# Normalized rows kept once by token, and small entries of token and gate in the experts' lists

### What does this kernel compute?

```python
x = x + xattn(layernorm(x), ctx)          # 16 heads of 16, width 256
h = layernorm(x)
xf = layernorm(h) * ln_g + ln_b           # 4096 x 256
scores, idx = top_k(xf @ router_w, 2)     # 8 experts
gate = softmax(scores)
# each expert: n = layernorm(xf) * g + b; x2 = clip(n @ W2 + b2, -20, 20)
#              hidden = clip((n @ W1 + b1) * x2 * sigmoid(x2)); clip(hidden @ Wo + bo)
out = sum over experts of gate_e * expert_e(xf)
x = x + out
```

### What does the change do?

The normalized rows are stored once, by token, with a plain transfer per pair. Lists hold entries of 8 bytes, a token number and a gate; they are filled with padding entries at the start, and GpSimd scatters entries into them (again 4 scatters a pair). A tile loads its entries (`load_info`) and GpSimd gathers the rows that they name, 128 rows per gather (`gather`). GpSimd's program in the expert phase is a gather for tile j and then the output scatter of tile j - 3; the gathers of tiles 0 and 1 stand in rounds 29 and 31. Cut to its core:

```diff
@@ -41,7 +41,7 @@
 
 WIDTH = 512
 ROW_HALF = 256
-Z_TOKEN, Z_G1, Z_G2, Z_FIRST, ZW = D, D + 1, D + 2, D + 3, D + 4
+ENTRY = 2
 CAP = TOKENS + ROW_HALF
 ROWS = TOKENS + ROW_HALF
 
@@ -166,10 +165,10 @@
     return c
 
 
-def pad_rows():
-
-    r = np.zeros((ROW_HALF, ZW), np.float32)
-    r[:, Z_TOKEN] = (TOKENS + np.arange(ROW_HALF)).astype(np.int32).view(np.float32)
+def pad_entries():
+
+    r = np.zeros((EXPERTS * CAP, ENTRY), np.float32)
+    r[:, 0] = (TOKENS + np.arange(EXPERTS * CAP) % ROW_HALF).astype(np.int32).view(np.float32)
     return r
 
 
...
-        z_rows = nc.dram_tensor("z_rows", [EXPERTS * CAP, ZW], F32, kind="Internal").ap()
+        z_rows = nc.dram_tensor("z_rows", [ROWS, D], F32, kind="Internal").ap()
+        lists = nc.dram_tensor("lists", [EXPERTS * CAP, ENTRY], F32, kind="Internal").ap()
...
-        is_first = sb("is_first", [P, 2, 4])
-        gate = [sb(f"gate{i}", [P, 4]) for i in range(4)]
-        token = [sb(f"token{i}", [P, 4], I32) for i in range(4)]
+        info = [sb(f"info{i}", [P, 4, ENTRY]) for i in range(4)]
...
-        z = [sb(f"z{i}", [P, 2, ZW]) for i in range(ZR)]
+        z = [sb(f"z{i}", [P, 2, D]) for i in range(ZR)]
+        entries = [sb(f"entries{i}", [P, 2, 2, ENTRY]) for i in range(ZR)]
...
@@ -487,8 +489,10 @@
                 load_x(i)
             e.wait_ge(zeros_ready, 1)
             for s in range(ROW_HALF // P):
-                e.dma_start(out[TOKENS + s * P:TOKENS + (s + 1) * P, :], zeros[:, :]).then_inc(
-                    f_dump, 16)
+                for rows_of in (out, z_rows):
+                    e.dma_start(rows_of[TOKENS + s * P:TOKENS + (s + 1) * P, :],
+                                zeros[:, :]).then_inc(f_dump, 16)
+            e.dma_start(lists, a["pad"]).then_inc(f_pad, 16)
 
             expert, row = {}, {}
             src_of = (a["W1"].rearrange("e (c p) n -> e p c n", p=P),
@@ -525,18 +529,28 @@
                     e.dma_start(raw[w][:, :, :], src.rearrange("e p c n -> (e p) c n")).then_inc(
                         f_raw[w], 16)
 
-            def load_rows(j):
-                if j >= 2:
-                    e.wait_ge(rows_t_mm, XBANK0[j - 1])
-                    e.wait_ge(gate_known, j - 1)
-                    e.wait_ge(token_kept, j - 1)
+            def load_info(j):
+
+                if j == 0:
+                    wait_stores(EARLY_TILES // 2)
+                if j == N_EARLY:
+                    wait_stores(PAIRS)
+                if j >= 4:
+                    e.wait_ge(f_scatter, 16 * SUB0[j - 3])
                 n = SUBS[j]
-                e.dma_start(zg[j % 2][:, 0:n, :], z_rows[bass.ds(row[j], n * P), :].rearrange(
-                    "(s p) d -> p s d", p=P)).then_inc(f_zg[j % 2], 16)
-
-            def wait_puts(upto):
-                for s, fl in enumerate(f_put):
-                    e.wait_ge(fl, puts(s, upto))
+                e.dma_start(info[j % 4][:, 0:n, :], lists[bass.ds(row[j], n * P), :].rearrange(
+                    "(p s) w -> p s w", p=P)).then_inc(f_info[j % 4], 16)
+
+            def wait_stores(upto):
+
+                for s in range(ZR):
+                    e.wait_ge(f_put[s], puts(s, upto))
+                    e.wait_ge(f_z[s], puts(s, upto) // 4)
+
+            def store_z(p):
+                e.wait_ge(z_made, 2 * p + 2)
+                e.dma_start(z_rows[2 * p * P:(2 * p + 2) * P, :].rearrange("(t q) d -> q t d", t=2),
+                            z[p % ZR][:, :, :]).then_inc(f_z[p % ZR], 16)
 
             for i in range(FIRST_ROUND, OVERLAP + 2):
                 nb = i // 2 + 1
@@ -553,40 +567,30 @@
                         load_ctx(nb + 2)
                 if i == EARLY_TILES + 9:
                     load_matrix(0, 0)
-                    wait_puts(EARLY_TILES // 2)
-                    load_rows(0)
+                    load_info(0)
                 if i == EARLY_TILES + 10:
                     load_matrix(0, 2)
-                    e.wait_ge(q_mm, BATCH)
-                    e.wait_ge(v_mm, BATCH)
                     load_expert(1)
-                    load_rows(1)
+                    load_info(1)
                 if 0 <= i - 2 < NT:
                     store_x1(i - 2)
                 if batch and i % 2 == 0:
                     store_values(nb)
                     spread_keys(nb)
+                if i % 2 == 0 and 0 <= i // 2 - 4 < PAIRS:
+                    store_z(i // 2 - 4)
 
             load_matrix(1, 1)
             load_matrix(1, 0)
-
-            def write_pads():
-                e.wait_ge(pads_known, 1)
-                for x in range(EXPERTS):
-                    first = e.value_load(pad_at[0:1, x:x + 1], min_val=0,
-                                         max_val=EXPERTS * CAP - ROW_HALF)
-                    e.dma_start(z_rows[bass.ds(first, ROW_HALF), :], a["pad"]).then_inc(f_pad, 16)
+            for p in range(OVERLAP // 2 - 3, PAIRS):
+                store_z(p)
 
             def tile(j, more=True):
 
-                if j == 3:
-                    write_pads()
+                if j == N_EARLY:
                     e.wait_ge(full_known, 1)
                 load_expert(j)
-                if j == 3:
-                    wait_puts(PAIRS)
-                    e.wait_ge(f_pad, 16 * EXPERTS)
-                load_rows(j)
+                load_info(j)
                 load_matrix(j - 1, 2)
                 load_matrix(j, 1)
                 load_matrix(j, 0)
@@ -597,8 +601,6 @@
                     e.wait_ge(fl, 16 * tiles)
                 for s, fl in enumerate(f_par):
                     e.wait_ge(fl, 32 * ((tiles - s + PR - 1) // PR))
-                for s, fl in enumerate(f_zg):
-                    e.wait_ge(fl, 16 * ((tiles - s + 1) // 2))
 
             for j in range(2, 4):
                 tile(j)
@@ -673,14 +675,15 @@
             def put_rows(p):
                 e.wait_ge(slot_made, p + 1)
                 e.wait_ge(g2_made, min(p, LATE_GATES) + 1)
-                e.wait_ge(marked, 2 * p + 2)
-                e.wait_ge(z_made, 2 * p + 2)
+                e.wait_ge(marked, p + 1)
+                if p == 0:
+                    e.wait_ge(f_pad, 16)
                 for t in range(2):
                     for k in range(2):
                         e.indirect_dma_start(
-                            out=z_rows, out_offset=bass.IndirectOffsetOnAxis(
+                            out=lists, out_offset=bass.IndirectOffsetOnAxis(
                                 ap=slot[:, 2 * p + t, k:k + 1], axis=0),
-                            in_=z[p % ZR][:, t, :], in_offset=None,
+                            in_=entries[p % ZR][:, t, k, :], in_offset=None,
                             bounds_check=EXPERTS * CAP - 1, oob_is_err=True).then_inc(
                                 f_put[p % ZR], 16)
 
@@ -695,44 +698,33 @@
             e.wait_ge(mv_ready, 1)
             e.wait_ge(f_const, 32)
 
-            def keep(j):
-                n, info = SUBS[j], zg[j % 2]
-                e.wait_ge(f_zg[j % 2], 16 * (j // 2 + 1))
-                e.wait_ge(f_par[j % PR], 32 * (j // PR + 1))
-                if j >= 4:
-                    e.wait_ge(f_scatter, 16 * SUB0[j - 3])
-                    e.wait_ge(y_scaled, SUB0[j - 3])
-                e.tensor_copy(token[j % 4][:, 0:n], info[:, 0:n, Z_TOKEN].bitcast(I32)).then_inc(
-                    token_kept, 1)
-                if j:
-                    e.wait_ge(gate_known, j)
-                e.tensor_scalar(is_first[:, 0, 0:n], info[:, 0:n, Z_FIRST],
-                                par[j % PR][:, X_E:X_E + 1], None, ALU.is_equal).then_inc(
-                                    first_found, 1)
-                e.tensor_scalar(is_first[:, 1, 0:n], info[:, 0:n, Z_FIRST],
-                                par[j % PR][:, X_E:X_E + 1], 1.0, ALU.is_equal,
-                                ALU.subtract).then_inc(first_found, 1)
-                e.wait_ge(first_found, 2 * j + 2)
-                for k, col in enumerate((Z_G1, Z_G2)):
-                    e.tensor_tensor(is_first[:, k, 0:n], is_first[:, k, 0:n], info[:, 0:n, col],
-                                    ALU.mult).then_inc(part_gates, 1)
-                e.wait_ge(part_gates, 2 * j + 2)
-                e.tensor_tensor(gate[j % 4][:, 0:n], is_first[:, 0, 0:n], is_first[:, 1, 0:n],
-                                ALU.subtract).then_inc(gate_known, 1)
+            def gather(j):
+                e.wait_ge(f_info[j % 4], 16 * (j // 4 + 1))
+                if j == 1:
+                    e.wait_ge(q_mm, BATCH)
+                    e.wait_ge(v_mm, BATCH)
+                if j >= 2:
+                    e.wait_ge(rows_t_mm, XBANK0[j - 1])
+                known = EARLY_TILES * P if j < N_EARLY else ROWS
+                for s in range(SUBS[j]):
+                    e.indirect_dma_start(
+                        out=zg[j % 2][:, s, :], out_offset=None, in_=z_rows[0:known, :],
+                        in_offset=bass.IndirectOffsetOnAxis(
```

(89 more changed lines are left out.)

### Where does the old version spend its time?

One profiled execution on the slowest core, in us unless ns is written; L12 is line 12 of the kernel. 1 busy time (PEld: TensorE's weight loads), 2 busy tenths in 40 slices (PEclk: granted clock), 3 DMA queues, 4 the chain that ended last, 5 costly groups with the idle time before them and its releaser, 6 DMA issues.

```text
span 999.5 us, 19448 instructions
## 1 busy us (share of the span) xinstructions
PE 936.0 (94%) x6368; PEld 831.7 (83%) x6368; DVE 791.7 (79%) x1770; ACT 682.6 (68%) x1347; POOL 423.8 (42%) x647
## 2 busy tenths in 40 slices
PE   4999999999989898999999999999999999999884
PEld 3788878878878787889888898989898989889883
DVE  2678888888986888788787888878888878787882
ACT  2667777677665766667676767767686777676761
POOL 4455576776774748123231506050424233140412
PEclk9999999999997999999999999999999999999998
DMA  6232333423362377346554556455555545555522
GB/s 149 42 63 48 71 77 74 101 63 79 76 173 88 127 246 200 107 128 168 164 148 155 129 186 143 156 126 190 133 155 151 177 129 159 153 124 185 158 57 23
DMA packets 131826, 126.95 MB, mean 127 GB/s; under 512 B 59825, under 2 KB 117121, under 8 KB 131585
## 3 DMA queue, kind: packets, MB, share of 16 engines
q1 hardware_dynamic: 118272, 107.60, 36.6%
q0 software_dynamic: 13440, 17.97, 10.2%
HBM read 99.26 MB, written 25.88 MB: 125 GB/s over the span
## 4 chain that ended last, share of the span: by engine, by line
PE 56%; DVE 15%; issue 9%; POOL 8%; ACT 7%; DMA 2%; SPq 1%; POOLq 0%; ACTq 0%; DVEq 0%
PE bank L1730 27%; PE bank L1760 14%; PE bank L1602 3%; DVE wl L1402 3%; PE bank L1542 2%; POOL z_rows L680 2%; PE bank L1579 2%; PE bank L1524 2%; ACT wh L912 2%; ACT yo L971 2%; DVE yo L1451 2%; POOL root L639 1%; POOL v_blocks L668 1%; DVE xl L1408 1%; PE bank L1709 1%
## 5 line engine op out<-in xcount | busy, mean ns | idle before, releaser
L733 POOL DMA_INDIRECT out_rows<-yo,token x72 | 127.7, 1773 | 420.6 <-ACT yo L971 406.0
L1730 PE MATMUL bank<-xh,wh 128*128 128x512 f32 (+1 forms) x768 | 265.1, 345 | 21.7 <-DVE hid L1433 16.0
L1730 PE MATMUL bank<-xl,wh 128*128 128x512 f32 (+1 forms) x768 | 260.0, 339 | 0.0
L1730 PE MATMUL bank<-xh,wl 128*128 128x512 f32 (+1 forms) x768 | 259.0, 337 | 0.0
L1402 DVE TENSOR_TENSOR wl<-raw,wh 128x1024 fp32r<-128x1024 f32 x144 | 173.6, 1220 | 27.8 <-ACT wh L912 27.4
L1730 PEld LDWEIGHTS bank<-xh,wh 128*128 128x128 f32 x768 | 146.5, 191 | 40.8 <-DVE hid L1433 19.8
L1760 PE MATMUL bank<-wh,hh 128*128 128x256 f32 x576 | 163.4, 284 | 1.8 <-DVE yo L1451 1.1
L1760 PE MATMUL bank<-wh,hl 128*128 128x256 f32 x576 | 163.0, 283 | 0.0
L1760 PE MATMUL bank<-wl,hh 128*128 128x256 f32 x576 | 162.9, 283 | 0.0
L1730 PEld LDWEIGHTS bank<-xh,wl 128*128 128x128 f32 x768 | 146.1, 190 | 16.2
L1730 PEld LDWEIGHTS bank<-xl,wh 128*128 128x128 f32 x768 | 146.7, 191 | 11.1
(11 more groups left out here) (166 smaller groups left out, 1848.9 us busy)
## 6 DMA issues: line engine op xcount, KB each, us to landing
raw<-in_W SPq DMA_DIRECT2D x48, 1024.0 KB, 5.0
raw<-in_Wo SPq DMA_DIRECT2D x24, 1024.0 KB, 6.1
shared<-z_rows SPq DMA_DIRECT2D x10, 520.0 KB, 5.0
xs<-in_x SPq DMA_DIRECT2D x32, 128.0 KB, 2.8
out_rows<-x SPq DMA_DIRECT2D x32, 128.0 KB, 2.3
bo_row<-in_bo SPq DMA_DIRECT2D x24, 128.0 KB, 3.9
zg<-z_rows SPq DMA_DIRECT2D x10, 260.0 KB, 3.6
k_blocks<-k_parts SPq DMA_DIRECT2D x128, 19.2 KB
```

The source lines that it names most:

```text
L733: e.indirect_dma_start(out=out, out_offset=bass.IndirectOffsetOnAxis(ap=token[j % 4][:, s:s + 1], axis=0), in_=yo[:, s, :], in_offset=None ...
L1730: mm = e.matmul(ps[:, h * cols:(h + 1) * cols], ws[j % 2][:, w, c, m * P:(m + 1) * P], xx[j % 2][:, c, 0:cols], start=(h == 0 and c == 0 a ...
```

### How long did it take before?

| | before |
|---|---|
| median of 3 runs | 1000.27 us |
| the profiled execution | 1001.59 us, span 999.5 us |
| TensorE matmul busy | 936.0 us (94%) |
| VectorE busy | 791.7 us (79%) |
| ScalarE busy | 682.6 us (68%) |
| GpSimd busy | 423.8 us (42%) |
| bytes moved by DMA | 126.95 MB, of which software queue 17.97 MB |

### What was expected?

The prediction took TensorE to set the time nearly everywhere, and summed 1000.3 + 2.4 (gathers delaying row work) - 0.5 (lighter ScalarE and DMA work) to about 1002 us, no real change; range 995 to 1009 us.

### Faster or slower?

Run time went up by 4.3%.

The changed kernel takes 1044.2 us (median of 10 runs, 1040.27 to 1049.46) against 1000.48 us before (10 runs, 997.15 to 1010.49): a ratio of 1.0431, with a 95% interval of 1.0396 to 1.0466. It is slower by 44 us where no change was forecast. The profiled execution took 1048.55 us, with a span of 1046.8 us; that is 47.3 us more than the 999.5 us of the profile before, and what follows splits these 47.3 us.

The account below looks back on a forecast made before the run.

Parts of the forecast that it names:

- TensorE sets the time: Nearly everywhere: TensorE is busy 94% of the span, so the change moves the time only on a chain TensorE waits for.
- the scatters cost GpSimd what they did: On GpSimd: scatters stay as many and keep their price, 0.98 us and 0.30 us between two.
- lighter DMA work: Half of the bytes scattered; with lighter ScalarE work it was to take back about 0.5 us.
- GpSimd idles most of the time and swallows the gathers: Expert phase: added gathers, four taking 5.1 us on GpSimd, fit into its idle time.
- the second group of gathers: Attention phase, near 320 us: four gathers take 5.1 us against 2.7 us of idle, pushing later work about 2.4 us on.
- nothing is lost at the end: Last tile: entries don't hold up the weight load, rows gathered by about 945 us are scaled only at 950.42 us; counted nothing.
- The strongest way to slower: Both gather groups delay the routing in full and the last tile's gather comes 2 us late: about 1010 us.

### Why was the prediction wrong?

The forecast was about 1002 us, no real change; the changed kernel took 1044.2 us.

The main cause is the writing of 8-byte entries side by side. A scatter of 128 entries puts those of one expert close together in its list, at places 8 bytes apart. Such a scatter lands in 4.9 us, and most transfers of the other queue that run beside it land 2 us and more later. GpSimd waits for the attention values and holds up the norms behind them; TensorE stalls (its matmuls waited 12.4 us in 5 waits in the 160 us from 130 us on, up to 2.8 us each). In the stall that was looked at closely it was then granted 1.2 instead of 2.4 GHz for a time. Over 17 of the 32 rounds the kernel lost 26.7 us: 18.9 us of longer matmuls at a lower clock (0.86 against 0.98) and 7.8 us of idle time. What of the loss belongs to the entries is shown by a kernel with both the store of the rows and the gather of tile 2 moved to better places: with its entries 256 bytes apart, all else kept but for the padding's time and one small operation, it took 1006.0 instead of 1032.9 us, and the 17 rounds 156.4 instead of 173.1 us.

The second cause is an order on GpSimd. The plain load of tile 2's rows, which SyncE issued, became a gather in GpSimd's program, behind twelve scatters that it doesn't need; TensorE waited 12.2 us. With that gather alone put ahead of the twelve, the kernel took 1027.4 instead of 1044.2 us; where the store had been moved already, the same step brought it from 1038.9 to 1032.9 us. So it is worth 6 to 17 us, and the wait itself was 12.2.

Together: of the 43.7 us the two moves give back 11.3 us, the distance of the entries 26.9 us, and 5.5 us are left.

Point by point:

- That TensorE sets the time, so that only a chain that it waits for can move it: this held. But the forecast looked for such chains in the old profile alone. The value loads were not on one there: they landed while GpSimd was still busy with scatters and norms. They landed only just in time, though; in two of nine cases GpSimd already waited 0.2 to 0.3 us for them. So 2 us more of landing were enough.
- That the scatters cost GpSimd what they did, since the time is that of issuing: right for GpSimd, 0.99 us and 0.30 us between two. The main step that failed stands behind it. The forecast took half the scattered bytes, and so lighter DMA work, for a gain, a part of 0.5 us. The scattered bytes fell by far more than half (the software queue moved 0.03 instead of 4.59 MB from 130 to 290 us), and it was no gain: the small writes landed later (4.9 us, where scatters of whole rows landed in 2.7 us) and made others late. No row of before showed how such a transfer lands, nor what it does to others. This term came out as a cost of 27 us.
- That in the expert phase GpSimd idles most of the time and swallows the gathers: wrong for tile 2, the second step that failed. The others looked cheap in the changed kernel (13.4 us are lost behind VectorE's last addition of the attention to the input, with the wait for tile 2 as 12.2 of them), but aren't free: with the gather of tile 2 moved, the part behind that addition still takes 3.8 us more than before, 6.6 us with the store moved too and 7.6 us with the entries apart as well. The idle share of the phase was read, not what stands ahead of each gather in the program. The twelve late scatters were in the trace, up to 381.9 us, while the rows of tile 2 had been requested at 354.43 us.
- That the second group of gathers pushes the work behind it 2.4 us on: the sum of durations was near. The rounds about these gathers, from the 29th of VectorE's 32 additions to the last, took 31.8 us before, 34.9 us after, 36.2 us with only the gather of tile 2 moved, 32.6 us with whole rows scattered and 30.9 us with the entries apart. A cost of 0 to 4 us is all that can be said. TensorE also waited 1.75 us, up to 338.73 us, for the gathered rows of tile 0, a wait that the forecast didn't have.
- That nothing is lost at the end: in the sum it held for the changed kernel. The last gather was issued by 984.0 us and the rows were scaled at 997.54 us, no later against the rest than before. But TensorE waits 3.03 us for the rows, which it didn't before. With the entries apart that wait is 3.71 us, and the clock in the 10 us around it (945.7 to 955.7 us) is 0.66, where the same stretch of before has 1.00. So the end is part of the 7.6 us named above.
- The strongest way to slower, 1010 us, counted only delays of GpSimd's own work and a late last gather, and left out both causes. With both causes removed, the kernel took 1006.0 us, 1.0033 times the kernel before (1.0009 to 1.0057). The forecast of 1002 us is near that, but not for its reasons: it put its 2.4 us ahead of the last addition, which this kernel reached at 330.6 us instead of 332.0 us, and nothing behind it, where 7.6 us were lost.

What was believed first after the result was wrong as well. The 256 KB store stands just ahead of the value loads in the queue, and the trace alone supports that it delays them. But the store alone, added to the kernel before, cost some 4 us (1.0037, 1.0004 to 1.007), and put behind the loads in the changed kernel it gave some 5 us back on its own and nothing that can be seen on top of the gather's move.

The Trainium skill, "DMA: Bandwidth & Descriptors", section "Specifications", says that a transfer wants 512 bytes or more for line rate and that below it the DMA engine does a read-modify-write. By that alone the kernels with 8-byte entries would be alike. They aren't: scatters landed in 4.9 us with the entries side by side and in 2.3 us with them 256 bytes apart, so size is not enough for the loss here, and the measurement decides.

The Trainium skill, "DMA: Bandwidth & Descriptors", section "Queues, rings and completion order", says that the write of a transfer's semaphore lands only after all earlier writes of that DMA engine, across its queues. This fits that loads and stores of SyncE's queue land late beside GpSimd's slow scatters (4.6 instead of 2.5 us) while the profile gives the software queue only 0.5% of the engines' time in that stretch. No run here tells it from a slower memory.

Open: what about the distance matters. Only 8 and 256 bytes were tried. With 256 bytes the entries stand further apart, each starts at a multiple of 256 bytes, and the lists spread over 32 times as much memory; the runs don't tell these apart, nor do they show that it is writes in flight at once that meet.

### What carries over to other kernels?

Cost a scatter by where its pieces land, not by its bytes: tiny records written side by side can slow the transfers that run beside them, and spacing them in DRAM cost little here. When a plain load becomes a gather on an engine that works in order, look at what stands ahead of it in that engine's program, tile by tile. And before a queue is called off the path, see by how many microseconds its transfers miss being waited for; a small stall is paid a second time where TensorE's clock falls behind it.

### What did the runs show of the hardware?

- Scatters of 128 entries of 8 bytes landed in 4.9 us (median) with the entries 8 bytes apart and in 2.3 us with them 256 bytes apart. Scatters of 1024-byte rows landed in 2.7 us.
- On GpSimd they cost the same to issue: 64 scatters of 1040-byte rows took 1.055 us each on average in the kernel before, 64 of 8-byte entries 1.058 us in the kernel after.
- Beside the slow ones, a 256 KB store on the other queue took 4.7 instead of 2.2 us, a 128 KB load 4.6 instead of 2.6 us, and two loads of 76.5 KB and 5.3 KB took 4.6 and 5.5 instead of 2.5 us each. A 128 KB store of the attention's result took 2.1 us in both.
- The packet times don't show it: from 130 to 290 us the software queue has 0.5% of the engines' time in the kernel after and 0.6% with the entries apart.
- A stall of 2.84 us, with TensorE busy 2.16 of 5 us, was followed by at least five microseconds at 1.2 GHz. In the 17 rounds the longer matmuls cost 2.4 times what the added idle time did (18.9 against 7.8 us), at a granted clock of 0.86 against 0.98.
